# Layer 0 source attention: order of masked values and source keys, grouping of score and value matmuls, and softmax signals per bank

**Profile.** The page is one execution under the profiler, slowest core; times in us unless marked ns, Lnnn a source line. Parts: engine busy times, 40 slices in busy tenths (PEclk is TensorE's granted clock), DMA queues, the critical chain, the costliest instruction groups (busy, mean ns, idle before and its releaser), DMA issues. The chain is left out here.

```text
span 1227.4 us, 21027 instructions
## 1 busy us (share of the span) xinstructions
PE 992.7 (81%) x7352; PEld 754.3 (61%) x7352; DVE 753.3 (61%) x2849; ACT 464.7 (38%) x1269; POOL 170.7 (14%) x238
## 2 busy tenths in 40 slices
PE   2989978987995743999999387788779877898778
PEld 1767767666774542777777265575557554676557
DVE  1446675664765542241341699667976699579964
ACT  0224323322332412422420155364545365455535
POOL 3010122113014021110100320102001110100010
PEclk9989978996996865999999698898879898999889
DMA  8010410012000005436430110001000000000000
GB/s 308 13 31 20 149 41 21 18 34 94 0 1 12 1 4 166 147 96 213 140 98 21 35 36 2 1 14 40 2 1 1 32 24 1 1 18 2 2 1 18
DMA packets 42281, 57.11 MB, mean 47 GB/s; under 512 B 7186, under 2 KB 35393, under 8 KB 41936
## 3 DMA queue, kind: packets, MB, share of 16 engines
q1 hardware_dynamic: 28624, 31.78, 8.3%
q0 software_dynamic: 5248, 14.69, 4.0%
q10 hardware_dynamic: 8320, 9.48, 2.4%
HBM read 45.97 MB, written 11.53 MB: 47 GB/s over the span
## 5 line engine op out<-in xcount | busy, mean ns | idle before, releaser
L1782 PE MATMUL bank<-xnT_b,l_expert_w 128*128 128x256 f32 x512 | 114.7, 381 | 3.7 <-ACT xnT_b L1555 3.7
L1782 PEld LDWEIGHTS bank<-xnT_b,l_expert_w 128*128 128x128 f32 x512 | 95.8, 190 | 16.9 <-ACT xnT_b L1555 4.7
L1738 PE MATMUL bank<-identf,kept 128*128 128x128 f32 x384 | 71.5, 348 | 27.5 <-DVE kept L1908 27.5
L1289 PE MATMUL bank<-w,hid 128*128 128x256 f32 (+1 forms) x384 | 85.5, 381 | 0.0
L1592 ACT ACTIVATE exps<-bank,nmax_b 128x256 f32<-128x256 f32 (+7 forms) x256 | 72.9, 396 | 27.2 <-DVE shared L1895 27.2
L1738 PEld LDWEIGHTS bank<-identf,kept 128*128 128x128 f32 x384 | 57.7, 180 | 38.7 <-DVE kept L1908 38.2
L1289 PEld LDWEIGHTS bank<-w,hid 128*128 128x128 f32 (+1 forms) x384 | 65.2, 172 | 19.4 <-issue 4.2
L1908 DVE SCALAR_TENSOR_TENSOR kept<-bank,top,exps 128x256 f32<-128x256 f32 (+7 forms) x256 | 72.6, 350 | 5.1 <-ACT exps L1592 5.1
L1555 ACT ACTIVATE shared<-bank 128x512 f32<-128x512 f32 x96 | 55.1, 597 | 52.2 <-PE bank L1738 52.2
L1228 ACT ACTIVATE hid<-bank,b 128x320 f32<-128x320 f32 x64 | 33.7, 527 | 106.4 <-PE bank L1270 106.4
L1270 PE MATMUL bank<-rowsT,w 128*128 128x320 f32 x256 | 73.0, 445 | 0.0
(11 more groups left out here) (240 smaller groups left out, 2071.6 us busy)
## 6 DMA issues: line engine op xcount, KB each, us to landing
w<-in_L_ffn_w SPq DMA_DIRECT2D x16, 1024.0 KB, 7.5
src<-in_ctxT SPq DMA_DIRECT2D x8, 512.0 KB, 3.4
patch<-in_ctx POOLq DMA_DIRECT2D x8, 512.0 KB, 6.5
slots<-zeros POOLq DMA_DIRECT2D x8, 320.0 KB, 9.5
l_expert_w<-in_L_ffn_expert_wT ACTq DMA_DIRECT2D x1, 2048.0 KB, 10.5
rows<-slots SPq DMA_DIRECT2D x8, 256.0 KB, 6.1
expert_rows<-outr SPq DMA_DIRECT2D x8, 256.0 KB, 2.2
y_dram<-y SPq DMA_DIRECT2D x8, 256.0 KB, 2.6
```

The lines of the kernel that those rows point to most:

```text
L1289: last = pe.matmul(bank[h][t][0:n, 0:D], hid[h][:, j, s0:s0 + n], w2[h][:, j, :], start=(j == 0), stop=(j == FT - 1))
L1738: last = pe.transpose(bank[h][q][:, n * P:(n + 1) * P], kept[h][:, o:o + P], identf[:, :])
L1782: last = pe.matmul(bank[h][e % 3][:, o * S:(o + 1) * S], g["expert_w"][:, k, e * D + o * P:e * D + (o + 1) * P], xnT[h][:, k * S:(k + 1) * ...
```

**Starting point.**

| | before |
|---|---|
| time, median of 3 runs | 1229.42 us (1227.15 to 1229.51) |
| profiled execution: its own time | 1229.06 us |
| profiled execution: span | 1227.4 us |
| TensorE matmul busy | 992.7 us (81%) |
| VectorE busy | 753.3 us (61%) |
| ScalarE busy | 464.7 us (38%) |
| GpSimd busy | 170.7 us (14%) |
| mean granted TensorE clock | 0.893 |

**Reference program.**

```python
src_trans = (src @ W_src.T + b_src) * src_mask[:, :, None]      # src: ctx_2048, 8 x 256 x 512
tgt_trans = (tgt @ W_tgt.T + b_tgt) * tgt_mask[:, :, None]      # tgt: layernorm(x), 8 x 256 x 256
src_key, src_val = split(src_trans, 2, axis=2)                  # 8 heads of 32
scores = einsum('bthd,bshd->bhts', q, k) / sqrt(32)
scores = where(src_mask == 0, -inf, scores)
attn = softmax(scores, axis=-1)
upd = einsum('bhts,bshd->bthd', attn, v)
x = x + concat([tgt, upd], axis=2) @ W_out.T + b_out
```

**Change tried.** On GpSimd the masked values, and the addition of the output bias to x, go ahead of the scatters. On TensorE the keys of the next turn's first sequence are projected before step 0 instead of in its steps, and the second sequence's keys and the values move to other steps. The mask row is added to two heads of a bank with one matmul of 512 columns, and the score matmuls alternate between two groups of 32 rows of the array. The values of two steps are multiplied together, going round four groups of 32 columns; for this the transposed probabilities get twice the room. Maxima, exponentials, normalising and transposes signal for each bank (two heads) and not for each step; VectorE takes the maxima one step earlier, and ScalarE puts the first two exponentials of a step ahead of the copy of the step before.

```diff
-        probs, probsT = sb2("probs", [P, GH, S]), sb2("probsT", [P, 2, 512])
+        probs, probsT = sb2("probs", [P, GH, S]), sb2("probsT", [P, 2, 2, 512])
...
 # GpSimd
+                def masked_values(b):
+                    h = b[1]
+                    pool.wait_ge(*vb_r(b))
+                    pool.wait_ge(*mask_in(b))
+                    for t in range(TB):
+                        pool.tensor_tensor(xv[h][:, t, :], vb[h][:, t, :], mask_col[h][:, t:t + 1].broadcast_to([P, D]),
+                                           ALU.mult).then_inc(xv_r.sem, 1)
                 for b in B:
                     power(N2, b)
+                masked_values(B[0])
+                masked_values(B[1])
+                for b in B:
+                    x = x_all[:, bass.ds(tile_of(b), TB), :]
...
+                    pool.tensor_tensor(x, x, out_b[:, :].unsqueeze(1).broadcast_to([P, TB, D]), ALU.add).then_inc(xb2.sem, 1)
                 if not first_turn:
                     for b in last:
                         to_slots(b)
                     finish(pool, [idle_sr])
-                for b in B:
...
 # ScalarE
-                def exps(b, ch):
+                def exps(b, ch, q):
...
-                    act.wait_ge(*nmax_r(b, ch + 1))
-                    for j in range(GH):
+                    act.wait_ge(*nmax_r(b, 2 * ch + q + 1))
+                    for j in (2 * q, 2 * q + 1):
...
                 for n, (b, ch) in enumerate(steps):
-                    evac(probsT[b[1]][:, 0, :], bank[b[1]][0][:, :], [pT_psum(b, ch + 1)], pT_a.sems[b[1]])
...
                     if n + 1 < len(steps):
-                        exps(*steps[n + 1])
+                        exps(*steps[n + 1], 0)
+                    evac(probsT[b[1]][:, ch % 2, 0, :], bank[b[1]][0][:, :], [pT_psum(b, 2 * ch + 1)], pT_a.sems[b[1]])
+                    if n + 1 < len(steps):
+                        exps(*steps[n + 1], 1)
...
 # TensorE
-                    for j in range(GH):
+                    for j in (0, 2):
+
+                        r0 = XD * (head(c, j) % (P // XD))
+                        pe.matmul(bank[h][j // 2][:, :], onesb[r0:r0 + 1, :], mask_bias[h][r0:r0 + 1, :].unsqueeze(1).broadcast_to([1, 2, S]),
+                                  start=True, stop=False, skip_group_check=True)
+                    for j in (0, 2, 1, 3):
...
-                        pe.matmul(o, onesb[r0:r0 + 1, :], mask_bias[h][r0:r0 + 1, :], start=True, stop=False)
                         last = pe.matmul(o, xq[h][r0:r0 + XD, f, t * P:(t + 1) * P], xk[h][r0:r0 + XD, f, :],
-                                         start=False, stop=True)
+                                         start=False, stop=True, skip_group_check=True)
...
                 def turn(b, ch):
                     h = b[1]
-                    pe.wait_ge(*pnorm(b, ch + 1))
                     for j in range(GH):
+                        if j % 2 == 0:
+                            pe.wait_ge(*pnorm(b, 2 * ch + j // 2 + 1))
...
+                        if j % 2:
+                            last.then_inc(pT_psum.sems[h], 1)
...
-                def values(b, ch):
+                def values(b, t):
...
+                    for first in range(2):
+                        for s in range(TB):
+                            for c, j in ((0, first), (0, first + 2), (1, first), (1, first + 2)):
+                                hd = head(c, j)
+                                f, r = divmod(hd, P // XD)
+                                last = pe.matmul(bank[h][2][XD * r:XD * (r + 1), f * S + t * P:f * S + (t + 1) * P],
+                                                 xv[h][:, s, hd * XD:(hd + 1) * XD],
+                                                 probsT[h][:, c, j // 2, ((j % 2) * TB + s) * P:((j % 2) * TB + s + 1) * P],
+                                                 start=(s == 0), stop=(s == TB - 1))
...
                 scores(*steps[0])
                 scores(*steps[1])
+                if not last_turn:
+                    pe.wait_ge(*src_in(after[0]))
+                    for c in range(DT):
+                        source_keys(after[0], 3, c)
                 for n, (b, ch) in enumerate(steps):
                     turn(b, ch)
-                    if n:
-                        values(*steps[n - 1])
+                    if n and steps[n - 1][1] % 2:
+                        values(steps[n - 1][0], steps[n - 1][1] // 2)
                     if ch < 3:
                         scores(b, ch + 1)
                     if not last_turn:
...
+                        if n == 1:
+                            pe.wait_ge(*src_in(after[1]))
+                            pe.wait_ge(*vb_r(b))
+                        if n in (1, 3):
+                            source_keys(after[1], 3, n // 2)
+                        if n == 5:
+
+                            pe.wait_ge(*kraw_r(after[0]))
+                        if n in (5, 6):
+                            source_values(after[0], n - 5)
+                values(steps[-1][0], TB - 1)
...
 # VectorE
                     for q in range(2):
...
+                        dve.tensor_reduce(smax[h][:, ch, 2 * q:2 * q + 2], bank[h][q][:, :].rearrange("p (c s) -> p c s", c=2), X,
+                                          ALU.max).then_inc(smax_r.sems[h], 1)
+                        dve.wait_ge(*smax_r(b, 2 * ch + q + 1))
+                        dve.tensor_scalar(nmax[h][:, ch, 2 * q:2 * q + 2], smax[h][:, ch, 2 * q:2 * q + 2], -XD ** -0.5, None,
+                                          ALU.mult).then_inc(nmax_r.sems[h], 1)
...
                 maxima(*steps[0])
-                normed(*steps[0])
+                maxima(*steps[1])
+                for q in range(2):
+                    normed(*steps[0], q)
                 for n, (b, ch) in enumerate(steps):
                     h = b[1]
+                    dve.wait_ge(*pT_psum(b, 2 * ch + 2))
+                    dve.tensor_copy(probsT[h][:, ch % 2, 1, :], bank[h][1][:, :]).then_inc(pT_v.sems[h], 1)
                     if n + 1 < len(steps):
-                        maxima(*steps[n + 1])
+                        for q in range(2):
+                            normed(*steps[n + 1], q)
+                    if n + 2 < len(steps):
+                        maxima(*steps[n + 2])
                     if n == 1 and not first_turn:
                         places(last_pair[1])
...
-                        if n in (3, 4):
-                            keys_out(after[n - 3], 3)
+                        if n in (2, 4):
+                            keys_out(after[n // 2 - 1], 3)
...
-                    if n + 1 < len(steps):
-                        normed(*steps[n + 1])
```

More of the change, by code:

```diff
@@ L275, in layer0 @@
         krec, qrec = sb2("krec", [P, DT]), sb2("qrec", [P, TB])
-        v_lin, kN = [[x[:, k, :].rearrange("p (t d) -> p t d", t=TB) for x in probsT] for k in range(2)]
+        v_lin, kN = [[x[:, 0, k, :].rearrange("p (t d) -> p t d", t=TB) for x in probsT] for k in range(2)]
         qT, ctxT, kvo = sb2("qT", [P, DT * S]), sb2("ctxT", [P, DT, D]), sb2("kvo", [P, DT, D])
@@ L324, in layer0 @@
         xq_psum, xq_r = sig("xq_psum", 1), sig("xq_r", DT)
-        sc_psum, smax_r, nmax_r = turns("scores_psum", 4), own_turns("smax_r", 4), turns("nmax_r", 4)
-        pexp, pT_psum, pT_a, pT_v = turns("pexp", 4 * GH), turns("probsT_psum", 4), turns("probsT_act", 4), turns("probsT_dve", 4)
-        den_r, pnorm = own_turns("den_r", 4), turns("probs_normed", 4)
+        sc_psum, smax_r, nmax_r = turns("scores_psum", 4), own_turns("smax_r", 8), turns("nmax_r", 8)
+        pexp, pT_psum, pT_a, pT_v = turns("pexp", 4 * GH), turns("probsT_psum", 8), turns("probsT_act", 4), turns("probsT_dve", 4)
+        den_r, pnorm = own_turns("den_r", 8), turns("probs_normed", 8)
         updT_psum, updT_r = sig("updT_psum", 1), sig("updT_r", 1)
@@ L468, in body @@
                 for b in B:
+                    power(N2, b)
+                masked_values(B[0])
+                masked_values(B[1])
+                for b in B:
                     x = x_all[:, bass.ds(tile_of(b), TB), :]
@@ L473, in body @@
                     pool.tensor_tensor(x, x, out_b[:, :].unsqueeze(1).broadcast_to([P, TB, D]), ALU.add).then_inc(xb2.sem, 1)
+                if not first_turn:
+                    for b in last:
+                        to_slots(b)
+                    finish(pool, [idle_sr])
                 if not last_turn:
@@ L561, in body @@
                 steps = [(b, ch) for ch in range(4) for b in B]
-                exps(*steps[0])
+                for q in range(2):
+                    exps(*steps[0], q)
                 for n, (b, ch) in enumerate(steps):
-                    evac(probsT[b[1]][:, 0, :], bank[b[1]][0][:, :], [pT_psum(b, ch + 1)], pT_a.sems[b[1]])
                     if n + 1 < len(steps):
-                        exps(*steps[n + 1])
+                        exps(*steps[n + 1], 0)
```

(43 more changed lines are left out.)

**Effect.** Run time went down by 3.5%.

The changed kernel took 1184.82 us (median of 4 runs, 1181.66 to 1188.28) beside 1229.47 us: a ratio of 0.9645, 95% interval 0.9621 to 0.9668, 44.7 us less. The profiled execution was the slowest of the four, 1188.28 us, with a span of 1186.6 us.

A forecast was written before the change was run, and what follows sets the result against it. The prediction took layer 0's second half, in turns 1 to 3, as a chain of eight softmax steps on which TensorE waits. Savings of 36 us (early stretch) and 10 us (step pace) make 46: 1229 becomes 1183 us, range 1167 to 1203.

The forecast's parts named there:

- turn 3, which the prediction marked down: Last turn of layer 0: no source work, perhaps a lower clock, so only 10 of 14 us saved on steps counted.
- The first term: First softmax and two steps, turns 1 to 3: masked values and keys moved ahead save some 12 us each, 36 together.
- Keys first: Keys projected ahead of step 0 fill TensorE's hole in the first softmax, so the clock should stay up; no separate size.
- The second term: Some 28 steps: wider scores and values free about 1 us of TensorE, saving 0.5 us each, 14 us, 10 counted.
- the split by bank: Rival: the wait only moves and splitting adds 0.4 us to a VectorE-bound step 32 times: 1240 us; chance of slower 0.03.
- TensorE is full at 5.33 us: In a softmax step, TensorE is fully busy for 5.33 us while it also projects sources.
- The pace of about 4.8 us: Softmax step after the change: VectorE sets the pace, some 4 us of work, with waits about 4.8 us.
- The clock: Granted clock, 0.52 between 168 and 176 us and 1.00 only after 200 us, should stay up after the change.

**Why the prediction was right in its time and only in part in its causes.**

**The time.** 1183 us was forecast, in 1167 to 1203, and 1184.8 was measured; 46 us off was forecast and 44.7 us measured. In the profiled execution the span fell by 40.8 us. Of the forecast, 36 us were to come from the first softmax and the first two steps of turns 1 to 3: that stretch gave 28.4 us (steps 1 and 2 are 29.8 us shorter, the first softmax is 1.3 us longer). 10 us were expected from the pace of the other steps, and steps 3 to 7 gave 8.9 us, though not where it was expected: turn 2 lost 0.5 us, and turn 3, which the prediction marked down, gave about 4. Turn 0, whose early steps it did not count, gave 3.3 us there. That the sum came within 2 us is partly luck.

**The main cause.** The gain has two causes. The first is TensorE's wait for the masked values, 18.1 us before and nothing after: with GpSimd's new order alone the kernel before went from 1228.4 to 1211.3 us. The second, the other 26.5 us (1211.3 to 1184.8), is two edits that pay most together. Before, TensorE was full at 5.33 us in a step with source work (busy 8.00 us of 8 in turn 1 from 200 to 208 us), and close behind stood a serial chain: ScalarE copied the last step's probabilities, then took four exponentials; only then VectorE normalised, and only then TensorE transposed. With only the maxima taken earlier this chain was seen whole, at 4.94 us. VectorE waited 50.2 us in layer 0 for exponentials. Letting two exponentials go ahead of the copy and signalling each bank opens the chain: the wait is 1.9 us. And TensorE's work in a step was cut: scores with their masks take 1.18 us instead of 1.54, values 1.0 us for two steps instead of 1.0 for one. The changed kernel without the new softmax order took 1219.8 us, 35 us of the 44.7 given back. The changed kernel without TensorE's new grouping and key places took 1201.3 us, with TensorE busy 8.00 us of 8 and steps with source work still at 5.33 us. Neither is a share to be added. On top of GpSimd's order the new softmax alone gave 10.0 us (1211.3 to 1201.3) and TensorE's part alone cost 8.5 us (1211.3 to 1219.8); on top of GpSimd's order and the new softmax, TensorE's part gave 16.5 us (1201.3 to 1184.8).

**The first term: masked values ahead and keys first leave 12 us a turn, 36 in three turns.** The wait was real, and moving the masked values alone took 17.1 us off; in that trace the stretch that the term speaks of was 22.3 us shorter. The whole change gave 28.4 us there, so the term was 7.6 us too large, and it named the wrong owners in part. In the whole change the move is not needed: with the scatters back in front the kernel took 1187.6 us, not to be told from 1184.8. Values taken for two steps at once are asked for behind the transposes of step 3 and not of step 1, when GpSimd is nearly done anyhow; the wait is 5.2 us there. Two edits cure the same wait, and the prediction read only one of them.

**Keys first.** They were to fill the hole of the first softmax and hold the clock up. With the keys put back into the steps the kernel took 1187.5 us, no difference that the interval bears out: what keys first gives in the early steps of turns 1 to 3 (5.9 us) is lost again in the later ones (7.5 us). The first softmax did not get shorter in turns 1 to 3: VectorE's first copy of transposed probabilities comes 8.8 to 9.4 us after the start of the source attention instead of 8.55.

**The second term: wider scores and values free TensorE, VectorE then sets the pace, and the steps give 10 us.** The size was near, and the mechanism failed. With TensorE's new work and the masked values first, but the old softmax order, steps 3 to 7 did not get shorter: they took 125.1 us in the four turns, against 105.0 before and 96.1 in the changed kernel. The prediction put the chain through ScalarE at nothing, and counted the split by bank only as a cost, of up to 0.4 us a step. Maxima a step ahead, without exponentials ahead of the copy and signals for each bank, gave 1216.9 us, with 45.0 us of waiting for exponentials left. "TensorE is full at 5.33 us" was right for steps with source work. The pace of about 4.8 us was near as well: steps 3 to 5 of turn 1 took 4.57, 4.92 and 4.62 us, and steps 6 and 7, in which the source values fall, 6.60 and 2.89, on average 4.72. That VectorE sets it is borne out only for steps 3 and 5, where its copies waited for nothing; in steps 4 and 6 they waited 1.10 and 2.79 us for transposes that stood behind source matmuls of TensorE. The engines wait for each other now: TensorE's wait for normalised probabilities fell from 27.2 to 10.5 us, and its wait for VectorE's copies rose from 3.5 to 21.6 us:

```profile
PE bank L762 <- DVE probsT L1044: 21.6, 16, 3.1
```

**The clock.** It was to stay up; it does so only in part. In turn 1 the granted clock was below full for about 25 us of the source attention before (168 to 182 and 185 to 196 us, so it was back sooner than the "only after 200 us" of the prediction) and for about 16 us after (169 to 180 and 196 to 201 us). Added up from windows of 0.5 us over the source attention of all four turns, TensorE was at the lower of its two levels, 1.2 GHz, for 99 us before and 72 us after. In turn 1 of the changed kernel TensorE was idle 1.4 us before the first transposes and 0.9 us before the next scores, and then fell to that level. What it costs is seen on the keys, eight matmul records each time, first at the lower level and then at the upper:

```profile
175.26 3.78 PE L626 MATMUL bank<-src,src_w 128*128 128x256 f32 x8
...
186.98 1.99 PE L626 MATMUL bank<-src,src_w 128*128 128x256 f32 x8
```

It goes with less work on TensorE being slower without the new softmax: there TensorE waited 34.2 us for normalised probabilities and was at the lower level for 126 us of the four turns, against 28.2 and 89 us with GpSimd's order alone. How much of the 8.5 us is the clock was not tried apart.

**Packing of small matmuls.** The values took 40.8 us of TensorE before and 18.8 us after, going round four groups of 32 columns instead of two. The Trainium skill, "TensorE: Matmul & The Clock Gate", section "Why this matters for your kernels", says that matmuls with M below 128 run concurrently when each output goes to its own 32 PSUM partitions and so to its own column group of the array. The trace agrees: at full clock 32 records took 1.08 us with four groups, and 16 records 1.07 us with two, so 2.0 times; the 2.2 times of the totals also hold the different clock. It does not follow that the kernel gets faster: with GpSimd's order and the old softmax it took 1219.8 us with TensorE's part and 1211.3 without.

**What stays open.** Whether the wider scores or the grouped values give more of TensorE's 16.5 us was not tried apart; the two together, with the keys left in the steps, gave 13.8 us (1201.3 to 1187.5). Nor were the exponentials ahead of the copy and the signals for each bank tried apart, nor the new softmax order alone on the kernel before, where the wait for masked values would have stood.

**What to carry to other kernels.**

In a loop that several engines pass round, look first for an engine that waits a little in every turn of it (here VectorE's 31 waits of up to 2.0 us for the exponentials, 50.2 us in all): that is a serial chain, which no busy share shows. Open the chain and cut the busiest engine's work together: here the opened chain alone gave 10.0 us, TensorE's lighter work alone cost 8.5 us with its clock lower for longer, and both gave 26.5 us. When two edits could each remove a wait, don't credit it to one before it has been put back alone.

**What the runs showed of the hardware that was not expected.**

A VectorE operation on two elements per partition took 1.24 us beside a GpSimd addition; 57 of the 64 of its kind took 0.17 us. From the timeline of the changed kernel in turn 1:

```profile
161.99 1.26 POOL L472 TENSOR_TENSOR x_all<-x_all,out_b 128x512 f32 x1
162.03 1.24 DVE L1024 TENSOR_SCALAR nmax<-smax 128x2 f32<-128x2 f32 x1
...
163.35 1.26 POOL L472 TENSOR_TENSOR x_all<-x_all,out_b 128x512 f32 x1
...
163.90 0.74 DVE L1024 TENSOR_SCALAR nmax<-smax 128x2 f32<-128x2 f32 x1
```

Both end with the GpSimd operation (163.25 and 163.27; 164.61 and 164.64 us), as if VectorE had stood still for it. With the scatters put back first these additions lie later: the same operations of the first softmax take 0.17 us, another one, at 181.94 us beside a GpSimd multiplication, takes 1.23 us, and VectorE's first copy of transposed probabilities in turn 1 comes 7.0 us after the start of the source attention instead of 8.85. GpSimd's new order pays back in the first softmax part of what it saves, 5.4 us over turns 1 to 3. The Trainium skill, "SBUF — State Buffer", section "Who interferes with whom", says that VectorE and GpSimd share a pair of ports, held for a whole instruction, and that `tensor_scalar` can be an operation that needs it; the trace agrees, at 1.24 us for 0.17.
